# Attention products with K=128 and 112 columns in place of K=64 and 56 columns

**Profile.** The page is one execution under the profiler, slowest core; times in us unless marked ns, Lnnn a source line. Parts: engine busy times, 40 slices in busy tenths (PEclk is TensorE's granted clock), DMA queues, the critical chain, the costliest instruction groups (busy, mean ns, idle before and its releaser), DMA issues.

```text
span 537.4 us, 22873 instructions; the slowest of 8 cores (514.4 to 537.4 us)
## 1 busy us (share of the span) xinstructions
PE 444.6 (83%) x9608; PEld 300.8 (56%) x9608; DVE 317.7 (59%) x712; ACT 332.3 (62%) x609; POOL 283.0 (53%) x428
## 2 busy tenths in 40 slices
PE   1798889887887988879879889888888988788665
PEld 1364547664665565646656656656665666555432
DVE  7322443774776476747756756767775777455542
ACT  1445544777677575757776767767765777765221
POOL 4414444665665364656664664656655666655510
PEclk9995676998999898999999989999998999999699
DMA  8960013388787668496886697788787666656675
GB/s 228 327 215 1 2 41 113 114 252 253 218 257 243 211 185 285 155 265 228 239 274 199 183 288 221 211 257 255 230 303 205 223 224 193 183 177 193 190 210 208
DMA packets 40181, 111.00 MB, mean 207 GB/s; under 512 B 7184, under 2 KB 7184, under 8 KB 40080
## 3 DMA queue, kind: packets, MB, share of 16 engines
q1 hardware_dynamic: 39936, 109.08, 64.9%
q10 hardware_dynamic: 144, 0.47, 0.4%
HBM read 63.39 MB, written 29.36 MB: 173 GB/s over the span
## 4 chain that ended last, share of the span: by engine, by line
PE 48%; POOL 21%; issue 18%; DVE 4%; ACT 2%; SPq 1%; DMA 1%; POOLq 1%; DVEq 0%; ACTq 0%
PE ps_h L678 13%; PE ps_e L696 11%; PE ps_m L662 10%; PE ps_z L635 6%; POOL att L326 4%; POOL cg L318 4%; POOL t L348 3%; PE ps_o L684 3%; POOL gscale L303 3%; POOL t L344 3%; PE ps_m L654 2%; DVE cent L520 2%; ACT hbd L386 2%; PE ps_m L655 1%; PE ps_m L647 1%
## 5 line engine op out<-in xcount | busy, mean ns | idle before, releaser
L678 PE MATMUL ps_h<-xt,a_wts 64*64 64x448 f32 x512 | 130.9, 630 | 41.9 <-issue 30.8
L386 ACT ACTIVATE hbd<-ps_h,h_bias,gscale 64x896 f32<-64x896 f32 x128 | 139.2, 1088 | 14.5 <-PE ps_h L678 12.8
L554 DVE SCALAR_TENSOR_TENSOR res<-ps_o,o_bias,xt 128x448 f32<-128x448 f32 x128 | 81.4, 678 | 105.9 <-PE ps_o L684 105.9
L696 PEld LDWEIGHTS ps_e<-xt,hbd 128*60 128x60 f32 x4096 | 124.9, 141 | 25.2 <-issue 24.7
L696 PE MATMUL ps_e<-xt,hbd 128*60 128x28 f32 x4096 | 131.9, 222 | 1.8 <-issue 1.8
L684 PE MATMUL ps_o<-zt,v_wts 64*64 64x448 f32 x512 | 121.5, 593 | 10.2 <-DVE res L554 10.2
L318 POOL TENSOR_TENSOR cg<-cent,g_all 128x448 f32<-128x448 f32 x32 | 36.5, 1142 | 131.7 <-DVE cent L520 131.7
L635 PE MATMUL ps_z<-att_bd,xs 64*64 64x56 f32 x4096 | 81.0, 227 | 16.2 <-issue 13.0
L678 PEld LDWEIGHTS ps_h<-xt,a_wts 64*64 64x64 f32 x512 | 40.6, 149 | 78.9 <-issue 78.3
L635 PEld LDWEIGHTS ps_z<-att_bd,xs 64*64 64x64 f32 x4096 | 71.1, 139 | 20.2 <-issue 13.5
L472 DVE BATCH_NORM_STATS2 stats<-xt 128x6 f32<-128x448 f32 x128 | 77.9, 616 | 1.5 <-DMA xt<-in_x_t 1.5
(11 more groups left out here) (59 smaller groups left out, 498.4 us busy)
## 6 DMA issues: line engine op xcount, KB each, us to landing
xs<-in_x_rows SPq DMA_DIRECT2D x64, 512.0 KB, 5.8
xt<-in_x_t SPq DMA_DIRECT2D x64, 448.0 KB, 6.9
out_t<-res SPq DMA_DIRECT2D x64, 448.0 KB, 5.2
att_bd<-att_t SPq DMA_DIRECT2D x256, 64.0 KB, 2.8
const<-in_consts ACTq DMA_DIRECT2D x1, 463.0 KB, 6.9
```

What stands on the lines that cost most here:

```text
L386: nc.scalar.activation(hbd[batch(b), q % 2, :, b, 0:ROWS].rearrange("p (y h) w -> p y h w", y=SIDES), ps_h[batch(b), :, 0:HALF].rearrange( ...
L554: nc.vector.scalar_tensor_tensor(out=res[:, q % RES_SLOTS].rearrange("p (i c w) -> p i c w", c=2, w=DATA)[:, :, c], in0=ps_o[:, c, 0:HALF] ...
L678: h = nc.tensor.matmul(ps_h[batch(b), j, 0:HALF], a_wts[batch(b), q % W_SLOTS], columns(q, HALF * j, HALF)[batch(b)], start=True, stop=True)
L696: e = nc.tensor.matmul(ps_e[FOUR * c:FOUR * c + TALL, m * ROWS:(m + 1) * ROWS], hbd[:, q % 2, 2 * g + j].rearrange("p b w -> p (b w)")[:, ...
```

**Timings so far.**

| what | before |
|---|---|
| median time | 543.57 us |
| profiled execution: its time, its span | 539.31 us, 537.4 us |
| granted TensorE clock, cores 0 to 7 | 0.928 to 0.972 |
| TensorE busy | 444.6 us (83%), 9608 matmul and 9608 weight-load instructions |
| weight loads busy | 300.8 us (56%) |
| VectorE busy | 317.7 us (59%) |
| ScalarE busy | 332.3 us (62%) |
| GpSimd busy | 283.0 us (53%) |
| memset of `att_bd` at the start (GpSimd, 128 x 6144) | 5.22 us |
| DMA | 111.00 MB, mean 207 GB/s |
| chain of waits, shares of the span | TensorE 48%, GpSimd 21%, issue 18%, VectorE 4% |

**Computes.**

```python
def layer(x):                        # x: (1024, 64, 14, 64) = batch, C, SEQ, EMB
    xn = group_norm(x)               # 32 groups of 2 of the EMB channels, mean and variance over C and SEQ
    q, k, v = (xn @ W.T + b for W, b in ((Wq, bq), (Wk, bk), (Wv, bv)))
    energy = einsum('bcqd,bckd->bcqk', q, k)          # 14 x 14 for each (b, c)
    energy1 = einsum('al,bclv->bcav', w_c, energy)
    att = softmax(layer_norm(energy1) * ln_g + ln_b, scaled by 1 / 8)
    return x + einsum('bcal,bclv->bcav', att, v)
```

**Change tried.** The four groups of 32 rows of `xs` (28 of them used) are contracted by one matmul with K=128 in place of two with K=64. `att_bd` gets four slots of 32 rows on its diagonal, so each matmul has 4 x 28 = 112 columns, and it is held in two buffers in place of three. The columns of z and of the output now stand in their natural order, so the result is one VectorE operation over 896 columns in place of two over 448.

```diff
@@ -27,7 +27,7 @@
 W_SLOTS = 4
 RES_SLOTS = 4
 B_SLOTS = 16
-BD_SLOTS = 3
+BD_SLOTS = 2
 
 Z_LAG = 8
 O_LAG = 9
@@ -123,7 +123,7 @@
         rden_s = sb("rden_s", [P, NB, PAIR])
         att = sb("att", [P, NB, QUAD])
         att_t = sb("att_t", [P, 2, 2, UNIT, BLOCKS, QUAD])
-        att_bd = sb("att_bd", [P, BD_SLOTS, SETS, 2, UNIT, BLOCKS, QUAD])
+        att_bd = sb("att_bd", [P, BD_SLOTS, SETS, 4, UNIT, BLOCKS, QUAD])
 
         ps_h = psum("ps_h", [P, SIDES, 512])
         ps_z = psum("ps_z", [P, 2, 512])
@@ -242,7 +242,7 @@
 
             def store(q):
                 k = q % RES_SLOTS
-                sp.wait_ge(res_ready, 2 * (q + 1))
+                sp.wait_ge(res_ready, q + 1)
                 sp.dma_start(out_t[q], res[:, k]).then_inc(stored[k], DMA)
 
             def move_attention(u):
@@ -253,7 +253,7 @@
                     for b in range(SETS):
                         for j in range(2):
                             rows, to = FOUR * c + QUAD * b, FOUR * c + QUAD * j
-                            sp.dma_start(att_bd[to:to + QUAD, k, b, j].rearrange("p u i w -> p (u i w)"),
+                            sp.dma_start(att_bd[to:to + QUAD, k, b, 2 * c + j].rearrange("p u i w -> p (u i w)"),
                                          att_t[rows:rows + QUAD, u % 2, j].rearrange("p u i w -> p (u i w)")
                                          ).then_inc(att_moved[k], DMA)
 
@@ -502,7 +502,7 @@
                     dve.wait_ge(mix_mm, q // UNIT - 1)
                 dve.wait_ge(gscale_ready, groups(q))
                 after(dve, hbd_ready, SETS * (q - B_SLOTS + GN_PAIRS))
-                after(dve, res_ready, 2 * (q - B_SLOTS + GN_PAIRS))
+                after(dve, res_ready, q - B_SLOTS + GN_PAIRS)
                 nc.vector.scalar_tensor_tensor(out=h_bias[:, k:k + GN_PAIRS], in0=h_sums, scalar=w_col[:, 0:1],
                                                in1=gscale[:, OWN, k:k + GN_PAIRS], op0=ALU.add,
                                                op1=ALU.mult).then_inc(h_bias_ready, 1)
@@ -542,7 +542,7 @@
             def transpose_attention(u):
                 dve.wait_ge(att_ready, u + 1)
                 if unit(u - 2):
-                    dve.wait_ge(att_moved[(u - 2) % BD_SLOTS], moves(u - 2))
+                    dve.wait_ge(att_moved[u % BD_SLOTS], moves(u - 2))
                 nc.vector.transpose(att_t[:, u % 2].rearrange("p j u i c -> p (j u i c)"),
                                     att[:].rearrange("p n c -> p (n c)")).then_inc(att_t_ready, 1)
 
@@ -550,12 +550,11 @@
                 k = q % B_SLOTS
                 dve.wait_ge(o_mm, SETS * (q + 1))
                 after(dve, stored[q % RES_SLOTS], fills(q - RES_SLOTS, RES_SLOTS))
-                for c in range(2):
-                    nc.vector.scalar_tensor_tensor(
-                        out=res[:, q % RES_SLOTS].rearrange("p (i c w) -> p i c w", c=2, w=DATA)[:, :, c],
-                        in0=ps_o[:, c, 0:HALF].rearrange("p (i w) -> p i w", w=DATA), scalar=o_bias[:, k:k + 1],
-                        in1=columns(q).rearrange("p (i c w) -> p i c w", c=2, w=DATA)[:, :, c],
-                        op0=ALU.add, op1=ALU.add).then_inc(res_ready, 1)
+                nc.vector.scalar_tensor_tensor(
+                    out=res[:, q % RES_SLOTS].rearrange("p (y w) -> p y w", y=SIDES),
+                    in0=ps_o[:, :, 0:HALF], scalar=o_bias[:, k:k + 1],
+                    in1=columns(q).rearrange("p (y w) -> p y w", y=SIDES),
+                    op0=ALU.add, op1=ALU.add).then_inc(res_ready, 1)
 
             def product_of_weights():
                 dve.wait_ge(const_loaded, DMA)
@@ -629,13 +628,12 @@
                 pe.wait_ge(xs_loaded[q % XS_SLOTS], fills(q, XS_SLOTS))
                 after(pe, zt_ready, q)
                 for i in range(BLOCKS):
-                    for c in range(2):
-                        for b in range(SETS):
-                            rows = slice(FOUR * c, FOUR * (c + 1))
-                            z = nc.tensor.matmul(ps_z[other(b), c, i * DATA:(i + 1) * DATA],
-                                                 xs[rows, q % XS_SLOTS, b, i],
-                                                 att_bd[rows, u % BD_SLOTS, b, :, q % UNIT, i, 0:ROWS],
-                                                 start=True, stop=True)
+                    at = i % (BLOCKS // 2) * 2 * DATA
+                    for b in range(SETS):
+                        z = nc.tensor.matmul(ps_z[other(b), i // (BLOCKS // 2), at:at + 2 * DATA],
+                                             xs[:, q % XS_SLOTS, b, i],
+                                             att_bd[:, u % BD_SLOTS, b, :, q % UNIT, i, 0:ROWS],
+                                             start=True, stop=True)
                 z.then_inc(z_mm, 1)
 
             def group_means(q):
@@ -672,7 +670,7 @@
             def wait_for_outputs(q):
                 pe.wait_ge(v_wts_ready, q + 1)
                 pe.wait_ge(zt_ready, q + 1)
-                after(pe, res_ready, 2 * q)
+                after(pe, res_ready, q)
 
             def h_columns(q, b, j):
                 h = nc.tensor.matmul(ps_h[batch(b), j, 0:HALF], a_wts[batch(b), q % W_SLOTS],
```

**Estimate beforehand.** TensorE, busy 83% of the span, was taken to set the pace. Longer product 28 us, less 20 us of pauses, plus 2 us memset: 10 us slower, less some 5 us of other waits, so 549 us, range 522 to 575 us.

**After the run.** The edit saved 4.4% of the run time.

The changed kernel takes 518.75 us (median of four runs, 518.54 to 521.35) against 542.20 us before (four runs, 540.39 to 545.29): the ratio is 0.9563, with a 95% interval of 0.9497 to 0.9629, so it is faster by 4.4%. The profiled execution took 518.66 us; its slowest core, core 2, spans 516.8 us, and the eight cores lie between 507.9 and 516.8 us (before, 514.4 to 537.4 us).

What follows compares the result with a forecast made beforehand.

Steps and rivals of the forecast that it cites:

- 0.44 us more a step, 28 us over 64 steps: TensorE's attention product: sixteen K=128 pairs of 93 ns make 1.49 us a step against 1.05, adding 28 us in all.
- other waits that shrink: Waits other than the pauses taken back, expected to shorten: some 5 us off the 10 us slowdown.
- I take 20 us back: TensorE's unexplained idle time, 31 us ahead of H and 13 us inside the attention product: 20 us given back.
- the rest of the change would not move the time: VectorE's two result operations joined: saves time that VectorE has to spare, since TensorE sets the pace.
- the way to the other side: Nearly all 44 us of TensorE pauses vanish with fewer instructions: about 530 us; faster by over 1% had chance 0.34.
- The larger memset: Memset of `att_bd` at the start, 5.2 us before: takes a third more, adding 2 us.

**Why the prediction was wrong.**

The forecast was 549 us, 1% slower, with a range of 522 to 575 us. Measured were 518.75 us, 4.4% faster: outside the range and on the other side.

**The main cause of the outcome.** TensorE ran out of code before the change and no longer does. Its code arrives in blocks of 256 instructions; a unit (two steps, 13.44 us when undisturbed) used 613 instructions, a block in 5.6 us, and 9 to 14 times on a core the next block was late. With these pauses and the half clock behind many of them, 24 units in the middle of the run lost 26.8 us; after the change they lost 1.4 us. Now a unit of 13.77 us uses 485, a block in 7.3 us, and there is at most one such pause on a core. With the new product left alone and 64 instructions a step put back elsewhere (H and the outputs in more pieces), the kernel took 537.09 us, and the pauses were back. With the old product left alone and 64 instructions a step taken out of the energies (half of which are then not computed), the kernel took 506.84 us, and most pauses were gone. With the two buffers and the single result operation alone it took 539.89 us. The kernel before took 539.18 us beside these three.

**"0.44 us more a step, 28 us over 64 steps".** This step took an attention product of 1.05 us to become one of 1.49 us, paid in each of 64 steps. The two column halves do run together at K=128, as it said. But the pair takes 104 ns (1.66 us for 32 instructions, 52 ns each), not the 93 ns taken from 448-column matmuls, so a step's product grew by 0.61 us. And it is paid in one step of two only: in the other, ScalarE and not TensorE sets when H starts, and the longer product fills the wait ahead of H, which fell from 1.27 to 0.80 us. In the paying step 0.2 us came back behind the outputs, where TensorE had waited for GpSimd, some 6 us over 32 units: about the 5 us that the forecast took off for other waits that shrink. The energies in that step gave 0.1 us. An undisturbed unit grew by 0.33 us, 10.6 us over 32 units, where the forecast had 28 less 5. The term was too large by more than half.

**"I take 20 us back".** This step failed, in two ways. TensorE's idle time that the profile puts down to nothing, 31 us ahead of H and 13 us inside the product, was taken as one pool of pauses, to be halved. They are two kinds. The wait of 1.27 us ahead of H, in one step of two, ends 0.2 us after ScalarE's last `hbd`, and the number of instructions does not touch it. The pauses inside the product, and some few at other places, are those for code, and nearly all of them went. And a pause was priced at its own length: they add up to 13 to 22 us on a core, but 24 units of the middle lost 26.8 us before and 1.4 us after, because the clock fell to half behind many of them. That was 25.4 us back in the middle stretch alone, in place of 20 us in the whole run, and none of it came out of the wait ahead of H.

**What was seen rightly.** That the rest of the change would not move the time, and that pauses for code, if that is what they are, are the way to a faster kernel; it stood there as the way to the other side, at about 530 us, with all 44 us given back and the full 28 us against them. The outcome went this way and still came out 11 us below that figure, for the two reasons above: less was paid for the product, and a pause cost more than its length. The larger memset took 6.9 us in place of 5.2, as estimated, but no delay by it shows: on the slowest core the first attention product starts at 83.7 us, before the change at 85.2 us.

**What to carry to other kernels.**

Where "issue" idle time shows up in the middle of a run of equal matmuls with no wait in the program, count the engine's instructions up to each pause: if all pauses stand at the same place modulo 256 and each ends the same short time after a packet of the instruction queue has landed (1.4 us here), the engine is short of code there, and fewer, larger instructions can be worth more than their streaming time says. Sort idle time by place before giving it one cause: here the pauses at one fixed place that recurred with nearly the same length (1.27 or 1.28 us in most units) were a wait for another engine, and absorbed longer work ahead of them. And price a pause of TensorE with the slow clock that may follow it.

**What the runs showed of the hardware.**

TensorE's code comes in packets of 16,384 bytes on a queue of its own; before the change a pause ended 1.3 to 1.6 us after a packet's landing, almost without exception. What made one block late and the next one timely was not tried: the trace does not show when a block is asked for. The Trainium skill, "Runtime: NRT & Kernel Launch", section "Instruction fetch mechanics", describes blocks of 16 KiB or 256 instructions that the sequencer fetches ahead, and says of crossing a boundary that the cost is "mostly hidden". The size of the block agrees with the trace; "mostly hidden" fits the changed kernel, which lost 1.4 us in 24 units; it does not fit the kernel before, which lost 26.8 us with an instruction every 8 ns in its bursts (128 in 1.05 us), and there the measurement decides.

At K=128 an instruction of 28 columns took 28 ns (1.78 us for 64), of 56 columns 31 ns, of 112 columns 52 ns; at K=64 in four quadrants one of 56 columns took 16.4 ns. So at K=128 half the columns, 28 in place of 56, saved only 3 ns: there something other than the columns sets the pace. The Trainium skill, "TensorE: Matmul & The Clock Gate", section "Step-by-step: what each phase is for", says that the time of a weight load goes by its columns and not by its rows; the trace agrees, with a median of 135 ns for 64 x 64 and 137 ns for 128 x 64.
